# Embedding stage of an early-fusion transformer: the table's sums split between TensorE and VectorE, all gathered text kept, the second weight pack loaded later

**Profiler page.** How to read it: one execution, slowest core, us unless ns; L and a number is a source line. 1 busy time by engine, 2 the same in 40 slices (tenths; PEclk the granted TensorE clock), 3 DMA queues, 4 the chain that set the end, 5 groups by cost and what they waited for, 6 DMA issues and landing times. The chain is left out here.

```text
span 3972.0 us, 64380 instructions
## 1 busy us (share of the span) xinstructions
PE 3529.4 (89%) x21036; PEld 1998.9 (50%) x21036; DVE 2087.2 (53%) x5167; ACT 2285.0 (58%) x6447; POOL 624.7 (16%) x885
## 2 busy tenths in 40 slices
PE   1469989999999998998989989997888899988998
PEld 1247734444444444663457733332677777774444
DVE  3137745555555553553457745553666666664444
ACT  0047745555555555664557756664777777774443
POOL 2731100000000000002321100001333333330000
PEclk7679999999999999998999989998999999999999
DMA  6620000000000000110000000000000000000000
GB/s 202 164 79 0 0 1 0 0 0 0 0 0 0 0 0 11 24 24 6 0 0 0 0 1 0 0 0 1 1 0 0 0 0 0 0 0 9 18 18 20
DMA packets 64835, 57.67 MB, mean 15 GB/s; under 512 B 47476, under 2 KB 62068, under 8 KB 64244
## 3 DMA queue, kind: packets, MB, share of 16 engines
q1 hardware_dynamic: 53366, 39.65, 4.0%
q10 hardware_dynamic: 7296, 12.85, 1.3%
q0 software_dynamic: 4096, 4.20, 0.5%
HBM read 40.88 MB, written 9.50 MB: 13 GB/s over the span
## 5 line engine op out<-in xcount | busy, mean ns | idle before, releaser
L1027 ACT ACTIVATE f_hid<-psum 128x384 f32<-128x384 f32 x1024 | 427.7, 493 | 305.1 <-PE psum L930 303.9
L1109 DVE TENSOR_TENSOR f_xg<-psum,f_xa 128x384 f32<-128x384 f32 x512 | 285.1, 557 | 452.2 <-PE psum L918 449.2
L930 PE MATMUL psum<-f_xg,f_folded 64*128 64x384 f32 x2048 | 400.9, 510 | 0.0
L2490 POOL TENSOR_SCALAR a_query_b<-a_query,weights_c_sbuf 128x384 f32<-128x384 f32 x256 | 314.0, 1245 | 489.2 <-DVE a_query L2399 489.2
L944 PE MATMUL psum<-f_hid,weights_b_sbuf 128*64 128x384 f32 x2048 | 373.3, 485 | 0.0
L2365 ACT ACTIVATE a_prob<-psum,a_peak 128x192 f32<-128x192 f32 x768 | 312.4, 446 | 13.5 <-DVE a_peak L2444 13.5
L2241 PE MATMUL psum<-a_key,a_query_b 128*128 128x192 f32 x1536 | 279.5, 332 | 6.5 <-issue 6.2
L2241 PEld LDWEIGHTS psum<-a_key,a_query_b 128*128 128x128 f32 x1536 | 252.9, 191 | 41.2 <-issue 24.5
L930 PEld LDWEIGHTS psum<-f_xg,f_folded 64*128 64x128 f32 x2048 | 177.2, 186 | 183.0 <-issue 122.8
L2255 PE MATMUL psum<-weights_b_sbuf,a_even 128*128 128x128 f32 x1152 | 152.4, 278 | 78.7 <-DVE a_even L2463 78.7
L2351 ACT ACTIVATE a_prob_t<-psum 128x384 f32<-128x384 f32 x256 | 111.6, 488 | 166.9 <-PE psum L2255 166.9
(11 more groups left out here) (292 smaller groups left out, 7032.9 us busy)
## 6 DMA issues: line engine op xcount, KB each, us to landing
emb_image<-images ACTq DMA_DIRECT2D x8, 1568.0 KB, 9.7
emb_image<-images SPq DMA_DIRECT2D x8, 1568.0 KB, 17.4
a_z<-a_o SPq DMA_DIRECT2D x256, 24.0 KB
weights_c_sbuf<-pack_c SPq DMA_DIRECT2D x1, 4512.5 KB, 13.5
out<-f_tokens SPq DMA_DIRECT2D x64, 64.0 KB, 1.7
emb_rows_of<-table SPq DMA_DIRECT2D x1, 3264.0 KB, 19.5
smooth<-emb_smoothed SPq DMA_DIRECT2D x1, 3136.0 KB, 10.1
weights_b_sbuf<-pack_b SPq DMA_DIRECT2D x1, 2498.5 KB, 11.5
```

The lines of the kernel that those rows point to most:

```text
L930: nc.tensor.matmul(chip.psum[:, 2 * (e % 2) + b, 0:QN], folded[half, e * F0:(e + 1) * F0], xg[half, e % ring, :], start=True, stop=True).t ...
L1027: last = nc.scalar.activation(hid[:, e % ring, b, :], chip.psum[:, 2 * (e % 2) + b, 0:QN], ACT.Relu)
L1109: nc.vector.tensor_tensor(xg[:, e % ring, :], chip.psum[:, 5, 0:QN], xa[:, u, :], ALU.mult).then_inc(xg_ready[e], 1)
L2490: last = nc.gpsimd.tensor_scalar(query_b[:, u, h, :, b, :], query[:, :].rearrange("p (c t) -> p c t", t=64), op["a3_heads"][:, 2 * h + b:2 ...
```

**Timings so far.**

| | us |
|---|---|
| time, median of 3 runs (lowest to highest) | 3969.75 (3968.27 to 3974.98) |
| time of the profiled execution | 3973.72 |
| its span | 3972.0 |
| table on chip, VectorE starts on the sums | 24.34 |
| store of the sums issued | 54.70 |
| GpSimd goes on after that store | 65.02 |
| indirect DMAs: start of the first, start of the last | 66.1, 231.8 |
| first transfer of the next phase issued | 237.88 |
| GpSimd busy in the span | 624.7 (16%) |
| TensorE matmul busy in the span | 3529.4 (89%) |

**Task.**

```python
def _L0_txt_ref(x, emb):                       # x: 128 x 128 indices, emb: 12500 x 64
    WEIGHTS = jnp.array([0.1, 0.2, 0.4, 0.2, 0.1])
    offsets = jnp.arange(-2, 3)
    idx = jnp.clip(x[..., None] + offsets, 0, INP_SIZE - 1)
    return jnp.einsum('btkh,k->bth', emb[idx], WEIGHTS)
...
h = _L0_tok_ref(x, L0_tok_W, L0_tok_b)         # two Haar levels, resized to 8 x 8, times W
h = jnp.concatenate([h, _L0_txt_ref(x_txt, L0_txt_emb)], axis=1)
h = h + _L0_attn_ref(_layernorm(h, axis=-1), ...)
```

**Change tried.**

- The table is loaded in two parts, one by SyncE (3328 values of each partition) and one by ScalarE's queue (3200 values).
- The sums of the first 3072 values of each partition ("near", six PSUM banks of 512) are made on TensorE: per bank five accumulating products of the table, shifted by 64 values each, with an identity scaled by the tap's weight. ScalarE copies each bank to SBUF. The other 3200 values ("far") are made by VectorE in five passes as before.
- The sums are stored in two transfers, near and then far, both issued by SyncE. The first indirect DMA waits for both.
- All eight lanes of text have a place of their own, over the table's tiles; GpSimd takes the indices straight from the token tile, without a copy and without waits between the 128 indirect DMAs.
- `pack_b` is loaded by SyncE after the two stores.
- The four turns are written out on every engine.

```diff
@@ -108,7 +108,7 @@
                 body(it)
 
 
-def embedding(chip, images, table, smooth):
+def embedding(chip, images, table, smooth, weights_b, pack_b, loaded_b):
 
 
 
@@ -132,19 +132,24 @@
         by_row = sb("by_row", [P, 2, 2, 2 * IMG])
         columns_of = sb("columns_of", [HALF, 2, 2, 512])
         maps = sb("maps", [P, 2, 2, 2, 4, side])
-        rows_of = sb("rows_of", [P, (ROWS + TAPS - 1) * D])
-        smoothed = sb("smoothed", [P, ROWS * D])
-        text = sb("text", [P, 2, group, D])
-        index = sb("index", [TT, 2, group], I32)
-        indexed, pool_passed = sem("indexed"), sem("pool_passed")
+        wide, banks = (ROWS + TAPS - 1) * D, 6
+        near = banks * 512
+        table_sbuf = sb("table", [P, wide + ROWS * D])
+        rows_of, smoothed = table_sbuf[:, 0:wide], table_sbuf[:, wide:wide + ROWS * D]
+        lanes_all = chip.quads // 4
+        text = table_sbuf[:, 0:lanes_all * group * D].rearrange("p (k j d) -> p k j d", k=lanes_all, j=group)
+        weights = sorted(set(TAP_WEIGHTS))
+        scaled = sb("scaled", [P, len(weights), P])
+        scaled_ready, near_done, near_kept, near_stored, pool_passed = (
+            sem("scaled_ready"), sem("near_done"), sem("near_kept"), sem("near_stored"), sem("pool_passed"))
         loaded = [sem(f"loaded_{s}") for s in range(4)]
-        fetched = [sem(f"fetched_{u}") for u in range(2)]
+        fetched = [sem(f"fetched_{k}") for k in range(lanes_all)]
         rows_done, by_row_act, by_row_dve = sem("rows_done"), sem("by_row_act"), sem("by_row_dve")
         turned, columns_act, columns_dve = sem("turned"), sem("columns_act"), sem("columns_dve")
         cols_done, maps_ready, embedded, image_placed = (
             sem("cols_done"), sem("maps_ready"), sem("embedded"), sem("image_placed"))
         summed, text_turned = sem("summed"), sem("text_turned")
-        table_loaded, table_stored = sem("table_loaded"), sem("table_stored")
+        near_loaded, far_loaded, table_stored = sem("near_loaded"), sem("far_loaded"), sem("table_stored")
         text_act, text_dve = sem("text_act"), sem("text_dve")
 
         block = ctx.enter_context(nc.Block())
@@ -153,10 +158,8 @@
             return isinstance(it, int) and it == 0
 
         def loop(eng, body):
-            body(0)
-            if chip.quads > 8:
-                with eng.Fori(1, chip.quads // 8) as it:
-                    body(it)
+            for it in range(chip.quads // 8):
+                body(it)
 
@@ -173,33 +176,28 @@
 
         @block.sync
         def _(sp):
-            sp.dma_start(rows_of[:, :], table).then_inc(table_loaded, 16)
+            sp.dma_start(rows_of[:, 0:near + (TAPS - 1) * D], table[:, 0:near + (TAPS - 1) * D]).then_inc(near_loaded, 16)
             load(sp, 0, 0)
+            sp.wait_ge(near_kept, banks)
+            sp.dma_start(smooth.rearrange("(p r) d -> p (r d)", p=P)[:, 0:near], smoothed[:, 0:near]).then_inc(near_stored, 16)
             sp.wait_ge(summed, TAPS)
-            sp.dma_start(smooth.rearrange("(p r) d -> p (r d)", p=P), smoothed[:, :]).then_inc(table_stored, 16)
-            with sp.Fori(1, chip.quads // 8) as it:
+            sp.dma_start(smooth.rearrange("(p r) d -> p (r d)", p=P)[:, near:ROWS * D],
+                         smoothed[:, near:ROWS * D]).then_inc(table_stored, 16)
+            sp.dma_start(weights_b, pack_b).then_inc(loaded_b, 16)
+            for it in range(1, chip.quads // 8):
                 load(sp, it, 0)
 
         @block.gpsimd
         def _(pool):
-            def body(it):
-                for u in range(2):
-                    k = 2 * it + u
-                    if not first(it):
-                        pool.wait_ge(text_turned, k - 1)
-                    pool.sem_inc(pool_passed, 1)
-                    nc.gpsimd.tensor_copy(index[:, u, :], chip.tokens[:, bass.ds(k * group, group)]).then_inc(indexed, 1)
-                    pool.wait_ge(indexed, k + 1)
-                    pool.sem_inc(pool_passed, 1)
-                    for j in range(group):
-                        nc.gpsimd.indirect_dma_start(
-                            text[:, u, j, :], None, smooth,
-                            bass.IndirectOffsetOnAxis(ap=index[:, u, j:j + 1], axis=0),
-                        ).then_inc(fetched[u], 16)
-
+            pool.wait_ge(near_stored, 16)
             pool.wait_ge(table_stored, 16)
             pool.sem_inc(pool_passed, 1)
-            loop(pool, body)
+            for k in range(lanes_all):
+                for j in range(group):
+                    nc.gpsimd.indirect_dma_start(
+                        text[:, k, j, :], None, smooth,
+                        bass.IndirectOffsetOnAxis(ap=chip.tokens[:, k * group + j:k * group + j + 1], axis=0),
+                    ).then_inc(fetched[k], 16)
 
         @block.tensor
         def _(pe):
@@ -250,19 +248,35 @@
                                                     start=True, stop=True)
                     last.then_inc(embedded, 1)
                 for u, k in lanes:
-                    pe.wait_ge(fetched[u], 16 * group * (it + 1))
+                    pe.wait_ge(fetched[k], 16 * group)
                     for g in range(8):
                         last = nc.tensor.transpose(chip.bank(u, g // 4)[:, g % 4 * TT:(g % 4 + 1) * TT],
-                                                   text[:, u, 2 * g:2 * g + 2, :].rearrange("p b d -> p (b d)"), ident)
+                                                   text[:, k, 2 * g:2 * g + 2, :].rearrange("p b d -> p (b d)"), ident)
                     last.then_inc(text_turned, 1)
 
+            pe.wait_ge(scaled_ready, len(weights))
+            pe.wait_ge(near_loaded, 16)
+            for n in range(banks):
+                for tap, weight in enumerate(TAP_WEIGHTS):
+                    at = tap * D + n * 512
+                    last = nc.tensor.matmul(chip.psum[:, n, :], scaled[:, weights.index(weight), :], rows_of[:, at:at + 512],
+                                            start=(tap == 0), stop=(tap == TAPS - 1))
+                last.then_inc(near_done, 1)
+            pe.wait_ge(near_kept, banks)
             loop(pe, body)
 
         @block.scalar
         def _(act):
+            act.dma_start(rows_of[:, near + (TAPS - 1) * D:wide], table[:, near + (TAPS - 1) * D:wide]).then_inc(far_loaded, 16)
+
             def body(it):
                 lanes = [(u, 2 * it + u) for u in range(2)]
                 load(act, it, 1)
+                if first(it):
+                    for n in range(banks):
+                        act.wait_ge(near_done, n + 1)
+                        nc.scalar.activation(smoothed[:, n * 512:(n + 1) * 512], chip.psum[:, n, :],
+                                             ACT.Copy).then_inc(near_kept, 1)
                 for u, k in lanes:
                     act.wait_ge(rows_done, k + 1)
                     nc.scalar.activation(by_row[:, u, 0, :], chip.bank(u, 0)[:, 0:2 * IMG], ACT.Copy).then_inc(by_row_act, 1)
@@ -301,14 +315,18 @@
                     nc.vector.tensor_copy(pairs_of(k)[:, 4:8, TI:T],
                                           chip.bank(u, 1).rearrange("p (g t) -> p g t", t=TT)).then_inc(text_dve, 1)
 
-            dve.wait_ge(table_loaded, 16)
+            for n, weight in enumerate(weights):
+                nc.vector.tensor_scalar(scaled[:, n, :], ident, weight, None, ALU.mult).then_inc(scaled_ready, 1)
+            dve.wait_ge(near_loaded, 16)
+            dve.wait_ge(far_loaded, 16)
+            far = smoothed[:, near:ROWS * D]
             for tap, weight in enumerate(TAP_WEIGHTS):
-                row = rows_of[:, tap * D:(tap + ROWS) * D]
+                row = rows_of[:, tap * D + near:(tap + ROWS) * D]
                 if tap == 0:
-                    last = nc.vector.tensor_scalar(smoothed[:, :], row, weight, None, ALU.mult)
+                    last = nc.vector.tensor_scalar(far, row, weight, None, ALU.mult)
                 else:
                     dve.wait_ge(summed, tap)
-                    last = nc.vector.scalar_tensor_tensor(smoothed[:, :], row, weight, smoothed[:, :], ALU.mult, ALU.add)
+                    last = nc.vector.scalar_tensor_tensor(far, row, weight, far, ALU.mult, ALU.add)
                 last.then_inc(summed, 1)
             loop(dve, body)
 
@@ -2825,9 +2843,8 @@
                     sp.dma_start(chip.embed[:, :], embed).then_inc(loaded, 16)
                     sp.dma_start(weights_a[:, :], pack_a).then_inc(loaded, 16)
                     sp.dma_start(chip.routes[:, :], routes).then_inc(loaded, 16)
-                    sp.dma_start(weights_b[:, :], pack_b).then_inc(loaded_b, 16)
                     sp.wait_ge(loaded, 64)
-            embedding(chip, images, table, smooth)
+            embedding(chip, images, table, smooth, weights_b[:, :], pack_b, loaded_b)
             chip.end_phase()
```

**Effect.** About level: a run takes 0.26% less time than it did.

| | before | after |
|---|---|---|
| time, median of 14 runs each, us | 3970.9 (3967.37 to 3976.62) | 3961.72 (3957.33 to 3962.89) |
| ratio, 95% interval | 1 | 0.9974 (0.9966 to 0.9982) |
| profiled execution: time / span, us | 3973.72 / 3972.0 | 3962.41 / 3960.7 |
| first indirect DMA starts | 66.13 | 55.32 |
| last indirect DMA ends | 232.75 | 215.05 |

What follows compares the result with a forecast made beforehand. The prediction took one chain as the bound: table load, VectorE's passes, store, GpSimd's 128 indirect DMAs. Gathers starting 9 us earlier plus 7.5 us saved between them made 16.5 us: 3969.75 to 3953 us, range 3945 to 3961.

Steps and rivals of the forecast that it cites:

- The table lands near 16 us instead of 24.3.: Start of the chain: with 2.5 MB of weights out of its way, the table load lands near 16 us, not 24.3.
- Thirty products take 27 us, with 2 us for the start at the lower clock, and end near 45.: TensorE's share of the sums: thirty 512-column products take 27 us, plus some 2 us of slow start, ending near 45.
- the nearness of 0.9: TensorE's products: one of 512 columns was forecast at about 0.9 us, from 364 ns for 192 columns.
- The stores, 10.3 us, set the first indirect DMA near 57, a gain of 9.: Near and far stores: the same 3.1 MB takes 10.3 us, so gathers start near 57 instead of 66.1, gaining 9.
- Waits, copies and turns cost 7.5 us between the indirect DMAs, and go.: GpSimd's gathers: of 166.6 us, the 7.5 us of index copies, waits and turns disappear.
- the sum used 1.24: GpSimd's 128 gather steps: 0.94 + 0.30 us each make 159 us, a pace forecast to stay at 1.24 us.
- TensorE's image work starts later, but has slack.: TensorE's image work during the gathers: it starts 9 us later but has slack in every turn.
- The tail stays at 5 us.: After the gathers: TensorE and the copies still need 5 us before the next phase starts.
- What the chain gains, the kernel gains.: After the chain everything is untouched, so its whole forecast gain of 16.5 us reaches the kernel's time.
- The case in which the prediction saw the kernel slower: TensorE's thirty products at half clock take 52 us; kernel ends near 3976. Slower by over 0.2% was given 0.03.

**Why the prediction was right in its direction and too large.**

**The main cause of the outcome** is that the table's sums reach DRAM earlier. With the table part alone (two table loads, products on TensorE, the weight pack behind the stores, everything else as before) the kernel took 0.9977 of the time before (0.9967 to 0.9987), where the whole change took 0.9974 (0.9966 to 0.9982); the next phase started at 228.6 us instead of 237.9. The forecast gain was 16.5 us, with a range from 9 to 25; the measured medians differ by 9.2 us and the ratio gives 10, at the low end of that range. Within it the place of the load of the weights (`pack_b`) weighs most: with these 2.5 MB put back ahead of the table, the next phase of the changed kernel started at 234.2 instead of 225.1, and the ratio was 0.999 (0.998 to 0.9999). The load of the table in two parts does little by comparison: behind the same weights it lands at 22.9 us in two parts and at 24.3 in one. The products on TensorE, the most conspicuous part, are worth 3.0 us: with all sums on VectorE the phase started at 228.1. The kernel then took 0.9983 of the time before (0.9974 to 0.9993), so the times alone do not resolve these 3.0 us, and the traces do. The text part of the change (eight places for the text, no waits or copies of indices between the indirect DMAs) adds less: beside the table part it moved the next phase from 228.6 to 225.1, and without the table part from 237.9 to 235.6, where the kernel's time did not change clearly (0.9995, 0.9985 to 1.0005). VectorE's five passes over everything take 30.3 us, and TensorE needs 27.4 for its half, so the split moves work to an engine that is hardly quicker with half of it. The two prices add up to more than the 10.8 us by which the indirect DMAs start earlier, since each was taken with the other part in place.

Point by point, as the prediction put it:

- *The table lands near 16 us instead of 24.3.* It landed at 15.6 to 15.9.
- *Thirty products take 27 us, with 2 us for the start at the lower clock, and end near 45.* They took 27.4 us in all, the slow start included, and ended at 43.05. The 27 us were too low for their own working: 364 ns for 192 columns make 0.97 us for 512 and 29 us for thirty. A product took 0.86 us at full pace, less by column than the narrower ones, and the slow start cost 1.7 us beyond thirty of these. So the nearness of 0.9 is in part luck.
- *The stores, 10.3 us, set the first indirect DMA near 57, a gain of 9.* It came at 55.3, a gain of 10.8. From the issue of the near store to that DMA it was 11.6 us; before, it was 10.3 us from the store to GpSimd's next work and 1.1 more for a copy of indices, which is gone.
- *Waits, copies and turns cost 7.5 us between the indirect DMAs, and go.* The 128 DMAs took 159.7 us instead of 166.6, so 6.9 went (the step between two of them is 1.249 us, where the sum used 1.24).
- *TensorE's image work starts later, but has slack.* It started 7.5 us later (43.7 instead of 36.3) and still ended early: TensorE then stood idle for 13.2 us until the last lane's text was there.
- *The tail stays at 5 us.* This is the step that failed. The tail, from the end of the last indirect DMA to the first transfer of the next phase, grew from 5.1 to 10.1 us. The prediction followed the data, whose path was indeed 4 us long again (215.05 to 219.2), and did not look at what else the barrier waits for. GpSimd's closing drain ended 2.1 us behind its last indirect DMA before, hidden under the transposes and copies, and 9.2 us behind it after, in the open. It takes back 5.0 us: with the text part of the change alone the kernel took 0.9995 of the time before (0.9985 to 1.0005), and the next phase started 2.3 us earlier, not 6.9. With the table part alone the drain ended 2.2 us behind the last DMA, and the tail was 5.3 us.
- *What the chain gains, the kernel gains.* The stage gained 12.7 us in the profiled executions; 1.7 were lost in the next phase, which took 276.4 us instead of 274.7, 0.8 of them at its start, where the clock of 1.2 GHz lasted 18.7 us instead of 17.0. With one idle copy of indices added to the changed kernel, the stage ended 0.5 us later than without it and the same phase took 273.5 us, so the loss is not tied to the change as far as these profiles tell.

So the sum is 10.8 + 6.9 - 5.0 = 12.7 us at the end of the stage where 16.5 were forecast, and 11.0 us remain behind the next phase. The case in which the prediction saw the kernel slower, all thirty products at half clock and 52 us long, did not occur: they went at half pace (1190 ns an instruction, against 592) for their first 2.9 us only. Twice the 27 us would have been 54, not 52.

**What stays open** is why the drain is long. Shown is what does not decide it by itself: the number of indirect DMAs (64: 9.4 us; 128: 9.2), the index copies and their waits (all eight, or one ahead of the last lane: 9.2), a stop of GpSimd's sequencer at every lane (9.2), GpSimd's hardware loop (turns written out in the kernel before: 2.1), and the table part with the text laid over it (2.2). It was long in all eight versions that had eight places and eight semaphores for the text and the turns of all engines written out. It was short in the three with two of each and the other engines in loops: the kernel before, the same with GpSimd's turns written out, and the changed kernel with the old text part. Which of these differences does it, or which of them together, was not tried apart. The three short ones have one more thing in common that the eight lack: a step of 3.18 us, instead of 1.25, between the first two indirect DMAs of the last lane. Whether that stop and the short drain have one cause is open too. The landing of the data is not it, since the last packet of the changed kernel's indirect DMAs ended 8.1 us ahead of the drain's end. The Trainium skill says in "Perfetto Trace Analysis", section "DMA Instruction — SWDGE (GPSIMD)", that the recorded end of such an instruction is when the last of its processors has written its descriptors, ahead of the end of the instruction itself. The trace agrees in so far as GpSimd stayed occupied for 9.2 us behind the recorded end of its last DMA; it doesn't show with what.

**What to carry to other kernels.**

A stage ends when the last engine reaches its barrier, and not when its data is ready: before a tail is called unchanged, look at the end of every engine's drain, above all at GpSimd's behind indirect DMAs, and at how much room it has under the data's path. Where a long chain begins with a load, ask first what is queued ahead of that load; here moving 2.5 MB that nobody needed for another 200 us was worth three times as much as splitting the arithmetic (9.0 us against 3.0 at the start of the next phase). When two spans agree to 0.2 us and suggest a law, change the quantity the law depends on. From the first indirect DMA to the end of the drain it was 168.8 us before and 169.0 after, as if every DMA had a fixed hidden share; with half of the DMAs the drain still ended 9.4 us behind the last one, so the agreement was chance.

**What the runs showed of the hardware.**

- GpSimd's drain ends 2.1 to 2.2 us behind its last indirect DMA in three versions and 9.2 to 9.4 us behind it in eight, with nothing in between.
- An indirect DMA of 128 rows of 256 bytes takes GpSimd 1.249 us from start to start (0.944 recorded and 0.30 idle), whether its indices lie in a tile of their own or in the token tile.
- A float32 product of 512 columns on 128 rows takes 0.86 us at full clock (five of them 4.29 us, from one of ScalarE's copies to the next), so five taps over 512 columns cost TensorE 4.3 us, where VectorE needs 2.5 (30.3 us over 6272 values).
- TensorE began the products at half its pace after 15.6 us without work: an instruction took 1190 ns at most, against 592. The full pace came 2.9 us later in the kernel after and 5.3 us later with the weights loaded first, and there the thirty products took 28.6 us instead of 27.4. The views give a granted clock of 1.00 for these first microseconds, but the trace holds no record of the clock there: the first one begins at 18.5 us in the kernel after and at 28.4 us with the weights loaded first, where the full pace sets in.

The products' line in the kernel after, with duration in ns as least, median and most:

```profile
L262 PEld LDWEIGHTS psum<-emb_table,emb_scaled x60: 190/190/337, 15.6 to 42.0; 128*128 128x128 f32 x60
L262 PE MATMUL psum<-emb_table,emb_scaled x60: 592/592/1190, 15.6 to 42.5; 128*128 128x512 f32 x60
```
